# Reordering work at the seams of a decoder layer: attention, long convolution, shared and routed experts

## The diff under test

- The first head's products go behind all norm scales of attention on GpSimd; its low part moves from GpSimd to VectorE, behind the barrier; the second head's products move from before the barrier to behind that low part.
- The logits of the last three heads are written to banks 4 and 5 and no longer to bank 1, and the next transposes into bank 1 wait only for the copy of the last ones.
- The first two groups' rows and the first eight staged rows are loaded within the convolution's last steps and not after the barrier. The wait for the last stores moves behind the barrier, with a wait on ScalarE ahead of the first expert's high part. Two tiles (c_n, c_nT) and the tile of zeros get other places in SBUF for that.
- GpSimd's split of the second expert's weights waits for the last low part of the hidden rows of the first four groups.
- In the last four groups, the adds and statistics of the fourth early tile move from behind the fourth hidden block to behind the first low parts of the next group.

```diff
+        c_n = sbc("c_n", [P, 4, D])
+        c_nT = sbc("c_nT", [P, 2, D])
         c_kvl = sbc("c_kvl", [P, 2, NC, KV], F32R)
...
+        def logits_bank(h, u):
+            return 4 + u % 2 if isinstance(h, int) and h >= H - 3 else 1
...
+            def load_first(h, u, r):
+                i = h - (H - 4) if isinstance(h, int) else -1
+                if i == 0:
+                    for n in range(4):
+                        sp.wait_ge(x_out[n], X2_OUT + 32)
+                    for n in range(AR):
+                        sp.wait_ge(x_in[n], LAST_IN)
+                if i >= 0:
+                    for t in range(2 * i, 2 * i + 2):
+                        load_tile(t)
+                        stage(t)
+
+            pipelined(sp, H, CR, [(load_head, 0), (store_x2, 7), (clear_sorted, 7), (load_first, 5)])
+            after_conv(sp)
+            for u in range(4):
+                sp.wait_ge(x_out[u], X2_OUT + 16 * H // 4)
-            for g in range(2):
-                load_group(g)
-            for t in range(AR):
-                stage(t)
...
             def x2_T(h, u, r):
                 pe.wait_ge(c_x2, h + 1)
-                wait(pe, r_lc, h)
+                if isinstance(h, int) and h > H - 3:
+                    pe.wait_ge(r_xTs, h)
+                else:
+                    wait(pe, r_lc, h)
...
             def first_expert_high():
                 act.wait_ge(e_win[0], 16)
+                for u in range(4):
+                    act.wait_ge(x_out[u], X2_OUT + 16 * H // 4)
...
+            dve.wait_ge(c_kvhd, 1)
+            nc.vector.tensor_tensor(c_kvl[:, 0], c_kv[:, 0], c_kvh[:, 0].bitcast(F32), ALU.subtract).then_inc(c_kvld, 1)
...
                     i = early_tile(k, j)
-                    if i is not None:
+                    if i is not None and j < SC - 1:
                         add_expert(i, 0)
                         add_expert(i, 1)
                         statistics(i, o_b[:, i % OR], o_a2, gathered.index(i) + 1)
...
+                    i = early_tile(k, SC - 1)
+                    if j == 0 and i is not None:
+                        add_expert(i, 0)
+                        add_expert(i, 1)
+                        statistics(i, o_b[:, i % OR], o_a2, gathered.index(i) + 1)
...
-            pipelined(pool, NSEG, AR, [(lambda s, u, r: scales(u, s), 5), (residual, 3), (diagonals, 0),
-                                       (first_products, 3)])
+            pipelined(pool, NSEG, AR, [(lambda s, u, r: scales(u, s), 5), (residual, 3), (diagonals, 0)])
+            products(0, 0, 0)
+            after_attention(pool)
+            pool.wait_ge(c_kvld, 1)
             products(1, 1, 0)
-            after_attention(pool)
...
             pool.wait_ge(r_wd, 2)
+            pool.wait_ge(m_hl, EARLY)
             split_weights(1, 1, 1)
```

More of the change, by code:

```diff
@@ L195, in decoder_layer @@
         c_zb = sbc("c_zb", [P, NC, ND - 2, W])
-        c_n = sbc("c_n", [P, 4, D])
-        c_nT = sbc("c_nT", [P, 2, D])
         c_kv = sbc("c_kv", [P, 2, NC, KV])
@@ L203, in decoder_layer @@
         c_kT = sbc("c_kT", [P, 4, NC, EXT * B])
-        zeros = sbc("zeros", [P, D])
         r_rw = sbc("r_rw", [E, D])
@@ L252, in decoder_layer @@
         l_scope = ExitStack()
-        l_scope.enter_context(nc.sbuf_tensor("l_below", [P, WR * 2 * WS + 4 * NC * GT * P + 2 * 512 + 2 * GT * D + 3 * D], F32))
+        l_scope.enter_context(nc.sbuf_tensor("l_below", [P, WR * 2 * WS + 4 * NC * GT * P + 2 * 512 + 2 * GT * D + 2 * D], F32))
+        zeros = l_scope.enter_context(nc.sbuf_tensor("zeros", [P, D], F32))
         r_l = l_scope.enter_context(nc.sbuf_tensor("r_l", [P, NT * E], F32))
@@ L453, in store_x2 @@
                 sp.dma_start(x2r[bass.ds(h * P, P)], c_n[:, u % 4]).then_inc(x_out[u % 4], 16)
[L455 to L458, removed]
             def group_rows(rows, g):
@@ L616, in logits @@
                 for c in range(NC):
-                    last = nc.tensor.matmul(ps[:, 1, 0:E], c_nT[:, u % 2, c * P:(c + 1) * P], r_rwT[:, c * E:(c + 1) * E],
+                    last = nc.tensor.matmul(ps[:, logits_bank(h, u), 0:E], c_nT[:, u % 2, c * P:(c + 1) * P], r_rwT[:, c * E:(c + 1) * E],
                                             start=(c == 0), stop=(c == NC - 1))
@@ L870, in copy_logits @@
                 act.wait_ge(r_lg, h + 1)
-                nc.scalar.activation(r_l[:, bass.ds(h * E, E)], ps[:, 1, 0:E], ACT.Copy).then_inc(r_lc, 1)
+                nc.scalar.activation(r_l[:, bass.ds(h * E, E)], ps[:, logits_bank(h, u), 0:E], ACT.Copy
+                                     ).then_inc(r_lc, 1)
             pipelined(act, H, CR, [(but_first(kv_high), 1), (copy_logits, 7),
@@ L1404, in products @@
                                         ).then_inc(c_kvd, 1)
-            def first_products(s, u, r):
-                if isinstance(s, int) and s == NSEG - 1:
-                    products(0, 0, 0)
-            pipelined(pool, NSEG, AR, [(lambda s, u, r: scales(u, s), 5), (residual, 3), (diagonals, 0),
-                                       (first_products, 3)])
+            pipelined(pool, NSEG, AR, [(lambda s, u, r: scales(u, s), 5), (residual, 3), (diagonals, 0)])
+            products(0, 0, 0)
+            after_attention(pool)
+            pool.wait_ge(c_kvld, 1)
             products(1, 1, 0)
-            after_attention(pool)
             def other_products(h, u, r):
@@ L1419, in kv_low @@
             def kv_low(h, u, r):
+                if isinstance(h, int) and h == 0:
+                    return
                 pool.wait_ge(c_kvhd, h + 1)
```

## The program it belongs to

```python
x = layernorm(x + dilated_attention(x))          # x: 16 x 256 x 512, segments of 128, 16 heads of 32
x = layernorm(x + long_conv(ctx, ctx, x, kernel, D, 8))
#   kv = einsum('bhil,bhjl->bijhl', k, v); y = irfft(rfft(kv, 2L) * rfft(kernel, 2L))[..., :L]
#   out = einsum('bijhl,bhil->bjhl', y + kv * D, q)
x = layernorm(x + moe(x))                        # 4096 tokens
#   logits = x @ router_w.T; top 2 of 16 by logits + bias, shares from the softmax
#   out = sum over both experts of share * (silu(x @ Wu[e]) * (x @ Wg[e])) @ Wd[e]
#   out = out + silu(x @ Su) * (x @ Sg) @ Sd      # one shared expert, 512 wide
```

## Baseline

| what | value |
| --- | --- |
| median of 3 runs | 1269.12 us |
| the profiled execution | 1272.58 us, span 1271.0 us |
| TensorE (PE) busy | 1167.8 us, 92% |
| VectorE (DVE) busy | 706.2 us, 56% |
| GpSimd (POOL) busy | 787.6 us, 62% |
| ScalarE (ACT) busy | 456.2 us, 36% |
| chain that ended last, by engine | PE 75%, DVE 9%, POOL 7%, issue 4%, DMA 2%, ACT 2% |
| granted TensorE clock, mean | 0.961 |

### Its profile

The page is one execution under the profiler, slowest core; times in us unless marked ns, Lnnn a source line. Parts: engine busy times, 40 slices in busy tenths (PEclk is TensorE's granted clock), DMA queues, the critical chain, the costliest instruction groups (busy, mean ns, idle before and its releaser), DMA issues.

```text
span 1271.0 us, 26554 instructions
## 1 busy us (share of the span) xinstructions
PE 1167.8 (92%) x8496; PEld 1024.5 (81%) x8497; DVE 706.2 (56%) x2067; ACT 456.2 (36%) x774; POOL 787.6 (62%) x583
## 2 busy tenths in 40 slices
PE   6884999999998999879998899999999999998996
PEld 5764999999998999857786788888888888776774
DVE  5882777776776777576444322223332223277776
ACT  3884333333433343242121133333333333313332
POOL 6898887877786886003758655468545730275552
PEclk9996999999999999879899899999999999999998
DMA  7996456565565654363787456556555533366752
GB/s 281 289 286 211 100 147 164 190 169 143 145 206 139 165 143 128 125 232 114 283 307 272 147 201 225 193 172 203 192 178 162 208 102 116 136 185 216 242 166 67
DMA packets 101912, 233.45 MB, mean 184 GB/s; under 512 B 11360, under 2 KB 11360, under 8 KB 99280
## 3 DMA queue, kind: packets, MB, share of 16 engines
q1 hardware_dynamic: 89008, 170.70, 43.1%
q0 software_dynamic: 12832, 61.88, 14.3%
HBM read 144.55 MB, written 87.98 MB: 183 GB/s over the span
## 4 chain that ended last, share of the span: by engine, by line
PE 75%; DVE 9%; POOL 7%; issue 4%; DMA 2%; ACT 2%; SPq 0%; POOLq 0%; DVEq 0%; ACTq 0%
PE ps L758 26%; PE ps L630 18%; PE ps L695 10%; PE ps L644 5%; PE ps L708 5%; PE ps L748 3%; POOL o_g L1506 3%; PE ps L617 2%; PE ps L588 2%; POOL a_diag L1376 2%; PE ps L740 1%; POOL n_rstd L1387 1%; DVE m_hTl L1232 1%; POOL a_x L1383 1%; DMA a_xT<-in_x_segments_columns 1%
## 5 line engine op out<-in xcount | busy, mean ns | idle before, releaser
L630 PE MATMUL ps<-c_kvh,c_gh 128*128 128x256 f32 (+1 forms) x640 | 201.6, 315 | 10.0 <-DVE c_za L1074 9.8
L1423 POOL TENSOR_TENSOR c_kvl<-c_kv,c_kvh 128x2304 fp32r<-128x2304 f32 x32 | 165.3, 5166 | 72.2 <-ACT c_kvh L836 71.0
L758 PE MATMUL ps<-e_ws,e_xTh 128*128 x632 | 204.5, 405 | 2.6 <-DVE e_xTl L1044 2.2
L630 PE MATMUL ps<-c_kvh,c_gl 128*128 128x256 f32 (+1 forms) x640 | 190.8, 298 | 0.0
L630 PE MATMUL ps<-c_kvl,c_gh 128*128 128x256 f32 (+1 forms) x640 | 190.5, 298 | 0.0
L1469 POOL TENSOR_TENSOR e_ws<-e_w,one 128x3072 fp32r<-128x3072 f32 x17 | 90.1, 5300 | 133.4 <-PE ps L758 121.5
L695 PE MATMUL ps<-m_xTh,e_ws 128*128 128x512 f32 x512 | 163.4, 398 | 5.7 <-DVE m_xTl L1044 5.7
L1055 DVE TENSOR_TENSOR c_zb<-ps,c_qT 128x160 f32<-128x160 f32 (+2 forms) x384 | 70.4, 239 | 113.8 <-PE ps L630 89.5
L758 PEld LDWEIGHTS ps<-e_ws,e_xTh 128*128 128x128 f32 x632 | 113.6, 189 | 23.8 <-issue 3.1
L630 PEld LDWEIGHTS ps<-c_kvh,c_gh 128*128 128x128 f32 x640 | 122.6, 192 | 12.4 <-DVE c_za L1074 6.9
L758 PE MATMUL ps<-e_ws,e_xTl 128*128 x316 | 125.3, 397 | 0.0
(11 more groups left out here) (167 smaller groups left out, 2445.8 us busy)
## 6 DMA issues: line engine op xcount, KB each, us to landing
e_w<-in_weights POOLq DMA_DIRECT2D x18, 1536.0 KB, 7.1
sorted_rows<-zeros SPq DMA_DIRECT2D x16, 1280.0 KB, 8.2
e_x<-sorted_rows SPq DMA_DIRECT2D x79, 256.0 KB, 2.7
sorted_results<-m_x SPq DMA_DIRECT2D x79, 256.0 KB, 2.1
c_kT<-in_ctx SPq DMA_DIRECT2D x32, 384.0 KB, 7.4
a_xT<-in_x_segments_columns SPq DMA_DIRECT2D x32, 256.0 KB, 4.1
a_x<-in_x_segments SPq DMA_DIRECT2D x32, 256.0 KB
x_reversed<-a_x SPq DMA_DIRECT2D x64, 128.0 KB, 3.6
```

The costliest lines, as they stand in the source:

```text
L630: last = nc.tensor.matmul(acc, a[:, u % 4, g], b[:, u % 2, m, lo:hi], start=(n == 0), stop=(n == 3 * (NC - c) - 1))
L758: last = nc.tensor.matmul(bank, a[:, c * P:(c + 1) * P], b, start=(n == 0), stop=(n == 3 * rows - 1))
L1423: nc.gpsimd.tensor_tensor(c_kvl[:, u % 2], c_kv[:, u % 2], c_kvh[:, u % 2].bitcast(F32), ALU.subtract).then_inc(c_kvld, 1)
```

## On the chip

The edit saved 0.9% of the run time.

The kernel after takes 1259.0 us (median of 4, 1256.48 to 1259.36), the kernel before 1269.79 in the same comparison (1267.32 to 1272.56): 0.991 of the time, 95% interval 0.9885 to 0.9935. That is 10.8 us, about half of the 20.4 forecast. The two profiled executions stand 16.1 us apart (spans 1271.0 and 1254.9), because they are the slowest of before and the fastest of after.

The account below looks back on a forecast made before the run. TensorE is busy for 92% of the span, so only its waits and the slow clock after them can be won. 2.7 + 2.2 + 9.9 + 5.6 = 20.4 us of 1269.1, so 1249 us, 1243 to 1257 in 8 of 10 cases.

Parts of the forecast that it names:

- the split: Weight split: with GpSimd's split after the last low part, 7.4 us of waiting and 2.5 of slow clock go, 9.9 us.
- The seam into the shared expert: Convolution to shared expert: early loads worth about 1 us, logits in other banks another 1.2; 2.2 us counted.
- The seam out of attention: Attention to convolution: scales go first, so the last stores and the barrier come some 2.7 us earlier; 2.7 us counted.
- The last groups: Transitions of the last groups: TensorE's 2.79 us wait behind an early tile's adds goes in two of three; 5.6 us.
- The rival: Moved split, products and adds become new waits at experts, second head and transitions' scales; time 1274; slower given 0.02.

## Review

### Why the prediction was right in direction and half in size

**The measured cause.** The kernel is faster because GpSimd's split of the second expert's weights no longer runs beside VectorE's last two low parts. With the wait ahead of that split added to the kernel before and nothing else, the kernel took 1261.78 us against 1270.21, so 8.4 us less; the whole change gave 10.8. Beside the split, two subtractions with both inputs in SBUF took 6.37 and 5.79 us; without it they take 0.69. TensorE's waits of 1.68 and 6.12 us shrank to one of 0.76, and the granted clock from 690 to 720 us rose from 0.78 to 0.94: 10.0 us less from the first down matmul to the sorted rows, where 7.4 us of waiting and 2.5 us of slow clock had been forecast. A product with one input in PSUM took 0.67 us beside the same split. That fits the Trainium skill, page "SBUF — State Buffer", section "SBUF: two separate sides": VectorE with two SBUF inputs and a GpSimd operation that reads SBUF exclude each other for a whole instruction. One point differs: the page gives the ports to whichever starts first, and by the records the first of the two subtractions began at 687.41 us, 0.50 us ahead of GpSimd's operation, and was stalled all the same; the measurement stands. By that rule the moved split would do no harm beside the adds of results that come from PSUM, and the trace agrees: they take 0.69 us beside it.

**The seam into the shared expert: right.** 2.2 us were counted, not the 6.22 us of the load wait, because VectorE's low parts of the weights would end next. The trace shows that: the load wait became 5.27 us of waiting for VectorE, and the products start 2.7 us sooner. This part was not run alone.

**The seam out of attention: wrong, 2.7 us counted and none won.** The step that failed is that the barrier opens earlier when the last rows' scales come earlier. The scales did come earlier, and the last store was issued 1.4 us sooner, but the barrier opened at 113.0 us before and at 113.6 after. It waits for the stores to land, and they stand in the DMA queues behind the context and kernel rows of the convolution's first four heads. In the kernel before two limits stood together: ScalarE was done 0.2 us ahead of the barrier, and the last store had been issued 1.9 us ahead of it. The change took the first away and left the other, and from the issue of the last store to the barrier it then took 3.9 us. That the queues were full could be read in the trace of before: from 96 to 113 us the share of its 16 DMA engines was 0.91. With the fourth head's loads moved behind the barrier it opened at 111.6 us, TensorE's wait there was 11.0 us and not 13.1 to 14.7 as in all other traces, and ScalarE ended it. That the low part, moved to VectorE, takes 2.5 us and isn't last was right.

**The last groups: wrong, 5.6 us counted and about 1 won.** The step that failed is that TensorE's wait of 2.79 us behind the adds is on the path in the second and third transitions, while the gathers hold only the first. With only the adds and statistics of each group's fourth early tile moved, the kernel took 1268.87 us against 1270.21, a ratio of 0.9996 with an interval of 0.9975 to 1.0017, so 3.2 us at most; the traces give 0.4 us for it alone and 1.3 in the whole change. From one group to the next the path doesn't go through TensorE: it is GpSimd's 16 gathers and 8 scales of a group, ScalarE's output rows that wait for the scales, the next group's first silu that stands behind these rows on ScalarE, VectorE's adds behind the silu, and the gathers into the buffers that the adds set free. Filling TensorE's wait only made the next one longer, 5.93 us where it was 2.66: TensorE now waits ahead of the next products, for a low part whose high part stands behind ScalarE's output row. When that high part was put ahead of the output row, the wait moved on to the first hidden block, 5.59 us, and the time stayed at 1259.28. When half of the gathers were left out, with the work of VectorE, ScalarE and TensorE unchanged, the kernel took 1243.35 us, 15.7 less than the kernel after.

**The rival** was that moved work turns into new waits and the time ends at 1274. New waits did come at the transitions, but they only replaced old ones: none made the kernel slower than before. The moved split ends at 700.2 us, where it was 700.3, and TensorE starts on the sorted rows at 700.15 and not at 715.87 without waiting for it.

**The sum.** The traces give nothing at the first seam, 2.7 us at the second, 10.0 at the split and 1.3 in the last groups, 14.0 in all. The timed runs give 10.8 us with an interval of 8.3 to 14.6, so the two failed terms are enough to explain what is missing from 20.4; whether the rest is paid in full is not settled. The split alone gave 8.4 us in the timed runs where its trace shows 10, and the interval of 5.8 to 11.7 spans both. Part of the 16.1 us between the two profiled executions is no gain of the change: from the first product of the first four groups to their last group's down matmuls, which it doesn't touch, it takes 138.2 us in the one and 135.1 in the other, and also 135.0 in the trace with the moved adds alone.

### What to carry to other kernels

When a wait of the busiest engine is to be filled, follow the other engines' order around the loop first: if another engine sets when the next stage's first operand is ready, the wait comes back under another name, as the 5.93 us here became 5.59. At a barrier, look for the second limit as well as the first, and at what stands in the DMA queues ahead of the last stores: here 896 KB of loads for a later stage held it by some 2 us, and moved behind it they cost nothing that the time shows. Put a long GpSimd operation on SBUF where VectorE works from PSUM: beside the same split VectorE's operations took 0.67 and 0.69 us with one input in PSUM, and 6.37 and 5.79 with both in SBUF.

### What was not expected of the hardware

The two-engine collision cost VectorE nearly GpSimd's whole instruction: 5.79 us for a 0.69 us subtraction that started 1.77 us into an operation of 7.01 us and ended 0.55 us after it. From the issue of the last store to the opening of the barrier it took 1.9 to 2.5 us in the three traces with GpSimd's old order and 3.9 to 4.5 in the four with the new one: the stores that were issued earlier landed no earlier, with the same 896 KB of the fourth head's loads ahead of them. With those loads moved behind the barrier it took 2.9 us, and there ScalarE, not the store, ended it.
